# Writing out both layers of a graph network, with twelve split slots in a chunk instead of nine

**Profile.** One profiled execution on the slowest core, in us unless ns is written; L12 is line 12 of the kernel. 1 busy time (PEld: TensorE's weight loads), 2 busy tenths in 40 slices (PEclk: granted clock), 3 DMA queues, 4 the chain that ended last, 5 costly groups with the idle time before them and its releaser, 6 DMA issues.

```text
span 2560.4 us, 34207 instructions
## 1 busy us (share of the span) xinstructions
PE 2047.0 (80%) x6620; PEld 1108.0 (43%) x6620; DVE 1383.9 (54%) x3307; ACT 1417.0 (55%) x2660; POOL 1508.6 (59%) x1590
## 2 busy tenths in 40 slices
PE   3257888888788788888883888888888988888898
PEld 3234444444444444444441444444444444444444
DVE  9646666566665666656653444444444444444444
ACT  8546555666566666656653555554444555544454
POOL 0066566666666666666635666666666666666663
PEclk9988989889999898999996899988899889988889
DMA  9986666767666776666636667666667767666674
GB/s 217 233 285 196 190 201 195 201 202 201 188 199 198 203 202 195 196 200 199 194 116 192 202 209 215 211 206 210 208 209 216 214 212 211 211 208 204 214 216 127
DMA packets 208669, 518.88 MB, mean 203 GB/s; under 512 B 58135, under 2 KB 58260, under 8 KB 208642
## 3 DMA queue, kind: packets, MB, share of 16 engines
q0 software_dynamic: 126560, 416.43, 55.6%
q1 hardware_dynamic: 81688, 101.76, 13.8%
q10 hardware_dynamic: 394, 0.40, 0.1%
HBM read 477.83 MB, written 40.64 MB: 202 GB/s over the span
## 4 chain that ended last, share of the span: by engine, by line
PE 53%; issue 17%; ACT 11%; DVE 9%; DVEq 3%; ACTq 2%; another core or an unknown queue 2%; DMA 1%; SPq 1%; POOL 1%; POOLq 0%
PE ps L966 19%; PE ps L1055 16%; PE ps L1051 7%; PE ps L1049 7%; ACT high L528 4%; PE ps L961 3%; ACT ps L528 3%; DVE low L838 2%; DVE hots_full L827 1%; DVE ps L866 1%; ACT hots_full L499 1%; DVEq L836 1%; DVE stats L869 1%; ACT arena L486 1%
## 5 line engine op out<-in xcount | busy, mean ns | idle before, releaser
L423 POOL DMA_INDIRECT arena<-table,idx_now x1582 | 1507.9, 953 | 1019.8 <-issue 607.7
L1055 PE MATMUL ps<-arena,hots_full 128*128 128x512 f32 x1260 | 666.0, 639 | 4.2 <-issue 4.2
L1049 PE MATMUL ps<-high,hots 128*128 128x512 f32 x952 | 550.6, 578 | 82.8 <-issue 79.3
L838 DVE SCALAR_TENSOR_TENSOR low<-arena,ps 128x512 fp32r<-128x512 f32 x476 | 353.2, 745 | 396.4 <-issue 260.4
L1051 PE MATMUL ps<-low,hots 128*128 128x512 f32 x952 | 409.0, 430 | 66.5 <-issue 66.5
L528 ACT ACTIVATE high<-arena 128x512 fp32r<-128x512 f32 x476 | 340.6, 716 | 50.6 <-issue 29.9
L528 ACT ACTIVATE ps<-arena 128x512 fp32r<-128x512 f32 x476 | 327.5, 688 | 72.8 <-issue 35.1
L842 DVE TENSOR_TENSOR low<-arena,ps 128x512 fp32r<-128x512 f32 x476 | 315.8, 680 | 75.5 <-issue 53.6
L961 PE MATMUL ps<-ident,arena 128*128 128x128 f32 x848 | 149.8, 306 | 227.3 <-ACT arena L550 134.5
L899 DVE SCALAR_TENSOR_TENSOR ps<-ps,scal,arena 128x512 f32<-128x512 f32 x53 | 40.2, 758 | 536.0 <-remote 508.0
L529 ACT CAST high<-arena 128x512 fp32r<-128x512 f32 x476 | 294.1, 618 | 47.5 <-issue 18.9
(11 more groups left out here) (112 smaller groups left out, 1306.2 us busy)
## 6 DMA issues: line engine op xcount, KB each, us to landing
arena<-table SPq DMA_DIRECT2D x106, 256.0 KB
arena<-table,idx_now POOLq DMA_INDIRECT x1582
arena<-in_x_dram SPq DMA_DIRECT2D x53, 256.0 KB
table<-arena SPq DMA_DIRECT2D x52, 256.0 KB
out_dram<-arena SPq DMA_DIRECT2D x52, 256.0 KB
table<-arena SPq DMA_DIRECT2D x10, 1120.0 KB
arena<-in_x_dram SPq DMA_DIRECT2D x9, 1120.0 KB
w_all<-in_L_gnn_W_dram SPq DMA_DIRECT2D x2, 1024.0 KB
```

Of the source, the lines that this page charges most:

```text
L423: nc.gpsimd.indirect_dma_start(out=rows[u][:, c, 0:RW if L == 0 else D], out_offset=None, in_=table[L][:, :], in_offset=bass.IndirectOffse ...
L838: nc.vector.scalar_tensor_tensor(out=low[a % NBUF], in0=rows[u][:, c, 0:D], scalar=rows[u][:, c, D:D + 1], in1=high_ps[a % NB][:, :], op0= ...
L1049: nc.tensor.matmul(tx_ps[u][:, :], hot, high[a % NBUF], start=c == 0, stop=False)
L1055: last = nc.tensor.matmul(tx_ps[u][:, :], hot, rows[u][:, c, 0:D], start=c == 0, stop=c == slots_of(i) - 1)
```

**Timings so far.**

| what | value |
|---|---|
| time, median of 3 | 2565.72 us (2565.56 to 2573.8) |
| the profiled execution: time, span | 2562.27 us, 2560.4 us |
| granted TensorE clock, mean | 0.919 |
| instructions in the trace | 34207 |
| busy: PE, PE weight load, DVE, ACT, POOL | 2047.0, 1108.0, 1383.9, 1417.0, 1508.6 us |
| chain that ended last: PE, issue, ACT, DVE | 53%, 17%, 11%, 9% |
| POOL's indirect gathers | 1582 of 953 ns |
| waits of PE from 1400 to 2500 us that end with "issue" | 68.1 + 57.6 + 23.8 us, before lines 1049, 1051 and 966, and 2.5 before 1010 |
| waits of PE from 200 to 1250 us, the longest sum | 109.6 us, for ACT's line 550, in 23 |
| DMA queue of the gathers | 416.43 MB, 55.6% of 16 engines |

**Task.**

```python
def prop(h):
    return segment_sum(h[src] * norm[:, None], dst, num_segments=x.shape[0])

def cheb_conv(x, src, dst, norm, W0, W1, b):
    return x @ W0 + prop(x) @ W1 + b

norm = -dinv[src] * dinv[dst]                  # dinv = 1 / sqrt(out degree), 0 where it is 0
h = maximum(layernorm(x), 0.0)
h = cheb_conv(h, src, dst, norm, W1_0, W1_1, b1)
h = layer_norm(h, gamma, beta)
h = where(h >= 0, h, 0.01 * h)
out = x + cheb_conv(h, src, dst, norm, W2_0, W2_1, b2)
```

**Modification.** The loops over the chunks become Python loops, in every engine: each chunk is written out, and all its waits are on constants. The conditional is moved out of the chunks: one choice ahead of both layers runs either the general path, now a simple kernel of its own, or the written-out layers. The copies of indices and target numbers go, since a written-out chunk can address them directly. Slots 4, 8 and 12 become split slots; nine pairs of buffers are taken in turn by a running number (`s % NH`), and some waits are merged: PE waits at a chunk's first slot for all its one-hot matrices, and ACT and DVE wait for buffers at every third split slot. In layer 2 all one-hot matrices of a chunk are made a chunk ahead.

```diff
-    SPLIT = (0, 1, 2, 3, 6, 7, 9, 10, 14)
+    SPLIT = (0, 1, 2, 3, 4, 6, 7, 8, 9, 10, 12, 14)
-    NBUF = 9
+    NH = 9
...
-        def chunks_of(engine, step):
-            step(0, 0, 0)
-            step(1, 1, 0)
-            with engine.Fori(0, NC // 2 - 2) as k:
-                step(2 * k + 2, 0, k + 1)
-                step(2 * k + 3, 1, k + 1)
-            for i in range(NC - 3, NC):
+        def chunks_of(step):
+            for i in range(NC):
                 step(i, i % 2, i // 2)
...
+        def split_summed(s):
+            n = (NC - 1) * NS + len(SPLIT_LAST)
+            L, s = s // n, s % n
+            return summed(L, s // NS, SPLIT[s % NS])
...
# POOL
+                for i in range(NC):
+                    u = i % 2
+                    for c in range(slots_of(i)):
+                        if c % GW == 0 and (L or i >= 2):
+                            pool.wait_ge(s_slot, summed(L, i - 2, c + GW - 1))
+                        n = i * SLOTS + c
+                        nc.gpsimd.indirect_dma_start(
+                            out=rows[u][:, c, 0:RW if L == 0 else D], out_offset=None, in_=table[L][:, :],
+                            in_offset=bass.IndirectOffsetOnAxis(ap=idx_all[:, n:n + 1].bitcast(U32), axis=0),
+                        ).then_inc(s_gath[u][c], 16)
...
# ACT, make_high
-                    a = SPLIT.index(c)
                     s = split_no(L, i, c)
+                    a = s % NH
...
-                    act.wait_ge(s_slot, last_use(L, i, a))
-                    round_row(L, high[a % NBUF], u, c).then_inc(s_high, 1)
+                    if s >= NH and s % 3 == 0:
+                        act.wait_ge(s_slot, split_summed(s - NH + 2))
+                    round_row(L, high[a], u, c).then_inc(s_high, 1)
...
# ACT, a chunk
-                    highs(0, 4)
-                    if L == 0 and at_least(i, 2):
+                    highs(0, 5)
+                    if L == 0 and i >= 2:
                         take_std(i - 2)
-                    highs(4, 5)
-                    if L == 0 and at_least(i, 2):
+                    highs(5, 6)
+                    if L == 0 and i >= 2:
                         make_sloped(i - 2, u)
-                    highs(5, 6)
+                    highs(6, 8)
                     copy_own(L, i, u)
-                    if at_least(i, 1):
+                    if i >= 1:
                         take_tx(L, i - 1, 1 - u)
-                    highs(6, 8)
-                    if at_least(i, 1):
+                    highs(8, 10)
+                    if i >= 1:
                         copy_txT(L, i - 1)
-                    highs(8, NS)
...
-                        copy_idx(L, i + 2, u)
+                    highs(10, NS)
...
# DVE, a chunk
-                    lows(0, 4)
-                    full_hots(L, i, u, h, (4, 5))
+                    lows(0, 5)
+                    factor_hots(L, i, u, h, (5,))
...
-                    if more:
-                        copy_loc(L, i + 1, 1 - u)
                     next_hots(0, 3)
-                    lows(6, 7)
-                    next_hots(3, 4)
-                    lows(7, 8)
-                    full_hots(L, i, u, h, (11, 12, 13))
-                    next_hots(4, 10)
                     lows(8, 9)
+                    next_hots(3, 5)
+                    lows(9, 10)
+                    factor_hots(L, i, u, h, (11, 13))
+                    next_hots(5, 10)
+                    lows(10, 12)
                     next_hots(10, SLOTS)
-                    general(L, i)
...
# PE, slots
+                        if c == 0:
+                            pe.wait_ge(s_hot, split_no(L, i, splits_of(i)[-1]) + 1)
+                            if L:
+                                pe.wait_ge(s_full, full_no(L, i, max(f for f in FULL if f < slots_of(i))) + 1)
                         if c in SPLIT:
-                            a = SPLIT.index(c)
-                            pe.wait_ge(s_hot, split_no(L, i, c) + 1)
+                            a = split_no(L, i, c) % NH
                             pe.wait_ge(s_high, split_no(L, i, c) + 1)
...
# every engine
+            with pe.If(bad > 0):
+                general(0)
+                general(1)
+            with pe.If(bad < 1):
...
+                layer(0)
...
+                layer(1)
```

More of the change, by code:

```diff
@@ L78, in gnn_kernel @@
     assert NT * TR == N and EP * EC == E and HC * HT == EC and HC % 2 == 0 and HT % 2 == 1
-    assert NC % 2 == 1 and NS % NB == 0 and SLOTS % GW == 0
+    assert NC % 2 == 1 and NH % NB == 0 and NS == 12 and SLOTS % GW == 0
     assert (NC - 2) * STRIDE + CAP < E and E - CAP_LAST < (NC - 2) * STRIDE + CAP and STATIC * (NC - 2) + P >= N - LAST
@@ L115, in gnn_kernel @@
         assert at_own + 7 == ROOMS and at_rooms + ROOMS * D + RW >= NT * D
-        high = [sb(f"high{a}", [P, D], F32R)[:, :] for a in range(NBUF)]
-        low = [sb(f"low{a}", [P, D], F32R)[:, :] for a in range(NBUF)]
+        high = [sb(f"high{a}", [P, D], F32R)[:, :] for a in range(NH)]
+        low = [sb(f"low{a}", [P, D], F32R)[:, :] for a in range(NH)]
         hots = sb("hots", [P, 2 * NS * P], F32R)
@@ L178, in gnn_kernel @@
         sortcmp = scratch
-        assert 2 * P * HC // 2 <= 2 * KC * D and at_ids + EC <= 5 * D and at_iota + TR <= 2 * (SLOTS - NS) * P
+        assert 2 * P * HC // 2 <= 2 * KC * D and at_ids + EC <= 5 * D
         dst_i = dst_f[:, :].bitcast(I32)
@@ L185, in gnn_kernel @@
         hist_ps, misc_ps = ps[5], ps[6]
+        junk = [ps[n][0:TR, :] for n in (0, 1, 3, 4, 7)]
         s_src, s_dst, s_nxt, s_edges = sem("src_in"), sem("dst_in"), sem("nxt_in"), sem("chunk_edges_in")
@@ L245, in split_no, with splits_of, summed @@
             return L * ((NC - 1) * NS + len(SPLIT_LAST)) + i * NS + SPLIT.index(c)
-        def is_last(i):
-            return isinstance(i, int) and i == NC - 1
+        def splits_of(i):
+            return SPLIT_LAST if i == NC - 1 else SPLIT
         def slots_of(i):
-            return SLOTS_LAST if is_last(i) else SLOTS
+            return SLOTS_LAST if i == NC - 1 else SLOTS
         def slot_no(L, i):
             return L * ((NC - 1) * SLOTS + SLOTS_LAST) + i * SLOTS
[L257 to L264, removed]
+        def summed(L, i, c):
+            if i < 0:
+                L, i = L - 1, i + NC
+            return slot_no(L, i) + min(c, slots_of(i) - 1) + 1
+        def split_summed(s):
+            n = (NC - 1) * NS + len(SPLIT_LAST)
+            L, s = s // n, s % n
+            return summed(L, s // NS, SPLIT[s % NS])
         def full_no(L, i, c):
@@ L361, in store_chunk @@
             def store_chunk(array, i, s):
-                if isinstance(i, int) and i == NC - 1:
+                if i == NC - 1:
                     sp.dma_start(array[N - LAST:N, :], stage[P - LAST:P, :]).then_inc(s, 16)
@@ L369, in _, with general, layer @@
             sp.wait_ge(s_tab, 2 * 16 * (NG - 1))
-            for L in range(2):
+            def general(L):
+                if L == 0:
+                    for target, array in ((bias1, b1), (gam, gamma), (bet, beta), (bias2, b2)):
+                        sp.dma_start(target, array.partition_broadcast(P)).then_inc(s_vec, 16)
+                    for k, w in enumerate((W20, W21)):
+                        sp.dma_start(weights[1][k], w.rearrange("(k p) n -> p k n", p=P)).then_inc(s_w[1], 16)
+                with sp.Fori(0, NC) as i:
+                    n = L * NC + i
+                    sp.wait_ge(s_gout, 16 * (n + 1))
+                    first = first_node(i)
+                    sp.dma_start(own[0], table[L][bass.ds(first, P), 0:D]).then_inc(s_gload, 16)
+                    if L == 0:
+                        sp.dma_start(scal[:, bass.ds(i * NSC, NSC)],
+                                     node_scales[bass.ds(first, P), :]).then_inc(s_gload, 16)
+                    else:
+                        sp.dma_start(xin[0], x[bass.ds(first, P), :]).then_inc(s_gload, 16)
+                    sp.wait_ge(s_gfin, n + 2)
+                    sp.dma_start((out if L else table[1])[bass.ds(first, P), :], stage).then_inc(s_gout, 16)
+                sp.wait_ge(s_gout, 16 * ((L + 1) * NC + 1))
+            def layer(L):
                 if L == 1:
@@ L388, in _ @@
                 array, s, s_ready = (out, s_out, s_fin) if L else (table[1], s_tab1, s_hs1)
-                def done(i, u):
-                    if at_most(i, NC - 5):
+                for i in range(NC):
+                    if i <= NC - 5:
                         sp.wait_ge(s_t2, L * NC + i + 3)
-                        load_own(L, i + 4, u)
+                        load_own(L, i + 4, i % 2)
                     sp.wait_ge(s_ready, i + 3)
                     store_chunk(array, i, s)
[L396 to L404, removed]
+                    if L == 1 and i <= NC - 3:
+                        load_residual(i + 2, i % 2)
+            sp.wait_ge(s_flag, 1)
+            bad = sp.value_load(flag_i[0:1, 0:1], min_val=0, max_val=1)
```

(166 more changed lines are left out.)

146 lines of the change are left out of this document (59 added, 87 removed).

**Forecast.** PE was to bound layer 2 and ACT layer 1: prologue about 135 us, layer 1 1,007, layer 2 912, seam and tail some 25, together 2,080 us. Range 1,990 to 2,220 us, 8 times in 10.

**After the run.** The edit cost 0.95% of the run time.

The changed kernel takes 2598.78 us (median of 10, 2581.58 to 2608.74) against 2571.41 us of the kernel before in the same series: ratio 1.0095, 95% interval 1.0065 to 1.0125. It is slower by about 1%, where 2,080 us was forecast. The profiled execution took 2584.84 us, its span is 2582.9 us, the mean granted clock fell from 0.919 to 0.883.

A forecast was written before the change was run, and what follows sets the result against it.

The forecast's parts named there:

- PE sets the end: Once layer 1 is running, PE bounds the kernel where the change acts; layer 2 goes from 23.8 to 17.2 us a chunk.
- its holes at the chunk boundary: PE's "issue" waits where the loop turns and the conditional is passed: some 150 us for fifty chunks, mostly lost in straight code.
- The slots after a hole run at half speed: PE in layer 2: a full-precision slot takes 1.71 us after a hole, 0.86 later; slow restart put at 2 to 3 us.
- Three moved slots save 1.2 us of PE: Per chunk: a full slot costs PE 0.86 us, a high-low pair two issues of 0.23; PE then needs 15.9 us.
- POOL's gathers stay under that: POOL's 15 gathers a chunk at 0.953 us make 14.3 us, under PE's 15.9.
- The sum: Whole kernel: prologue, layer 1 from 21.8 to 19 us a chunk, layer 2 from 23.8 to 17.2, seam and tail: 2,080 us.
- In layer 1 ACT limits at 17 to 19 us: Layer 1, per chunk: 24 roundings 0.61 us apart with four other passes make 17 us on ACT; 19 taken in the total.
- its waits for the variance: ACT in layer 1 waited 204.7 us in 36 waits for VectorE's variance; expected mostly to shrink, not to add.
- The strongest way to the other side: Instruction fetch during gathers: three holes of 2.3 us a chunk over 106 chunks add 730 us, near 2,800; slower given 0.05.

**Why the prediction was wrong.**

The main cause: neither before nor after does the engines' work set the period, but the loop between POOL and PE. POOL issues 15 gathers a chunk at 1.25 us each, 18.8 us, and stands still for the rest of some 22.5 us until PE's signals free rows. With no gathers after each layer's second chunk the kernel before took 2029.28 us and the changed one 2134.46, where with all gathers they take 2571 and 2599; with ten of the fifteen gathers the changed one took 2150.2, and with all fifteen at a quarter of the bytes 2647.34. Without gathers the changed kernel needs 20.6 us a chunk in layer 1 and 16.0 in layer 2; with them it takes 23.1 and 22.5. A shorter PE chain had nowhere to go. That POOL's pauses are so long because PE's signals come late is what the traces suggest, but no run tested it by itself.

Point by point:

- *PE sets the end, and its holes at the chunk boundary come from the loop and the conditional, so straight code wins them back.* This is the step that failed: PE did not set the end. Without gathers the same loops and conditionals ran at 17.2 to 17.6 us a chunk, with a granted clock of 1.00 and in layer 2 with no hole. The holes before the first slots did go with straight code, from 125.7 us to 3.0 between 1400 and 2500 us, but the time did not follow: PE stood before its dense products instead, 169.2 us where it had been 23.8, waiting for copies by ACT, all of which began 1.9 to 11.3 us after PE had ended the transposes that they copy: ACT was idle and waited for PE's late signals. The loop's holes showed only while gathers ran, and what they were is not shown. The Trainium skill's page "Runtime: NRT & Kernel Launch", section "Instruction fetch mechanics", says that a taken branch can force a fetch of instructions and that kernels prefer unrolling for it. No run here shows such a fetch: the instruction queues moved 27 packets in the whole run of the loop kernel, and without gathers the loop kernel follows the close of a chunk with the next slot at once. Written out with nine split slots the kernel gained 1.7%; which of its changed waits gave it was not taken apart. POOL's waits for ACT's copy of the indices, 25.7 us in the kernel before, are one that went.
- *The slots after a hole run at half speed.* True as a fact, and it stayed true: after the change a dense product behind a hole took 6.36 us instead of 3.43. With gathers and holes gone the mean granted clock was 0.991 in the loop kernel, where it had been 0.919, and in the changed kernel, with more time in holes, it was 0.883. So it was no gain to be had apart from the holes.
- *Three moved slots save 1.2 us of PE, which then needs 15.9 us a chunk.* Right: 15.96 us in layer 2 without gathers, against 17.2 for the loop kernel. It was only not the limit.
- *POOL's gathers stay under that, at 15 x 0.953 = 14.3 us.* Mis-sized: the 0.30 us between two issues was left out, so the term is 18.8 us and already above PE's 15.9. Its pauses for freed rows, another 3.7 us, were not counted at all. POOL's row on the page, 1,582 gathers with 1,508 us busy and 1,020 us idle, was the place to see it. The sum also set out from 21.8 and 23.8 us a chunk for the two layers; counted from close to close they took 22.6 and 22.5, together 0.5 us less.
- *In layer 1 ACT limits at 17 to 19 us, and its waits for the variance shrink.* The waits did shrink, from 204.7 us to 88.6 between 400 and 1250 us. But ACT and DVE hand the rounded slots to each other through three PSUM banks with DVE's epilogue in between, and without gathers that chain took 20.6 us a chunk, where the loop kernel took 17.6. So even with the gathers out of the way the change loses 3 us a chunk in layer 1 and gains 1.2 in layer 2.
- *Why slower at all, by 1%.* The written-out part alone is 1.7% faster than the kernel before, the three added splits cost 2.7%. Most of that is the depth of the buffers: nine pairs hold a whole chunk of nine split slots, but only three quarters of twelve. With twelve pairs the changed kernel took 0.9855 of the time before, 2.1 to 2.4 points better. In the profiled executions the loss and the gain both lie in layer 1, where a chunk took 22.6 us before, 23.1 changed and 22.4 with twelve pairs. On which path the missing depth costs time is not shown: ACT waited for buffers in all of these kernels, and in layer 1 longest in the faster one with nine split slots.
- *The strongest way to the other side: holes from instruction fetch bring the time near 2,800 us.* Not what happened. The instruction queues moved 1.59 MB instead of 0.29, but without gathers the written-out layer 2 ran with no hole.

What stays open: by which path POOL's issuing delays PE's signals, and whether the signals or the products themselves were held, since the trace models the ends of matmuls. Shown is that they are late for 46% of the recorded signals before and 29% after, 4% with ten gathers, and under 1% without gathers. This share does not order the times of the kernels with fifteen gathers: written out with nine split slots it is 38%, with twelve pairs of buffers 41%, and both are faster than the changed kernel, while the run with a quarter of the bytes, at 24%, was slower. The steep step between ten and fifteen gathers may be POOL's natural pauses, which let the signals out; that was only argued, as no run put pauses in by hand. Nor did any run give the gathered rows a third set of buffers, which would tell the pauses for freed rows from the issues.

**What to carry to other kernels.**

Before you shorten the engine on which the chain lies, take the transfers out of a copy of the kernel and time it: here that shows at once that 465 to 540 us are not the engines'. Count the producer of the data with the pitch of its instructions, not their busy time, and with the wait for freed buffers. When you move work to the engines that run ahead, give them buffers for the whole distance they ran ahead before.

**What the runs showed of the hardware.**

- While POOL issued indirect gathers one behind the other, PE's semaphore signals could come microseconds after the end that the trace gives the matmul that carries them: of those over 1 us late, half were over 3.5 us late before the change and 4.0 after, a tenth over 10.8 and 7.9, and in one burst a dozen came within 0.6 us. Of ACT's and DVE's recorded signals in the same traces, a third to two fifths of all, about 1 in 100 was over 1 us late. Where an "issue" or "remote" wait of these traces had such a burst at its end, as the wait of 5.67 us before ACT's copy, it was a wait for PE.
- An indirect gather of 128 rows cost POOL 1.25 us, one of 32 rows 1.17: a quarter of the bytes saved 6% of the issue.
- A loop with a conditional in every chunk left no hole on PE at a chunk boundary of layer 2 once no gathers ran; with gathers, 125.7 us of holes stood before the first products of the chunks, and they were gone in straight code.
